# Block 0's recurrence ahead of the router, and the routing's VectorE work spread over two blocks

## The diff under test

Block 0's recurrence is put ahead of most of the router's transposes on TensorE and ahead of their copies on ScalarE. In ScalarE's program the square root for its decay comes before the gate's tanh. The routing's operations on VectorE are interleaved with the rest of block 0 and with block 1, which is written out for that. The matmuls that rank the tokens move behind block 0's MLP. GpSimd normalises blocks 3, 5 and 7, VectorE block 4. The softmax of two values is written with a tanh, so that it needs no exponential, and its sum and reciprocal go. Two weights are loaded into another buffer, and one final silu (`silu_final(0)`) moves to a later place.

```diff
@@ gpsimd
+            for b in (3, 5, 7):
+                pool.wait_ge(shift_done, b // 2 + 1)
+                for t in range(b * BT, (b + 1) * BT):
+                    last = pool.tensor_scalar(xn[:, t, 0:P], x_sb[:, t, :], mv[:, t, 0:1], rstd[:, t : t + 1],
+                                              ALU.subtract, ALU.mult)
+                last.then_inc(xn_done[b], 1)
...
-            pool.wait_ge(weights_ready, 1)
+            pool.wait_ge(weights_ready, 2)
@@ tensor
-            turn_x(0)
             turn_h(0)
-            turn_x(1)
-            for b in range(NB):
-                logits(b)
-                if b + 2 < NB:
-                    turn_x(b + 2)
-                if b == 2:
-                    pe.wait_ge(w_lo_done, 2)
-                    pe.wait_ge(hT_lo_done, 1)
-                    rec_pair(0)
-                if b == 3:
-                    rec_pair(1)
...
-            run_block(0, before=0)
+            pe.wait_ge(w_lo_done, 2)
+            pe.wait_ge(hT_lo_done, 1)
+            rec_pair(0)
+            rec_pair(1)
+            turn_x(0)
+            turn_x(1)
+            pe.wait_ge(t_decay_done, 1)
+            rec_chunk(2, 0, 0)
+            rec_chunk(2, 1, 0).then_inc(pair_done, 1)
+            turn_h(1)
+            logits(0)
...
+            rec_pair(0)
+            logits(4)
+            project(0)
+            turn_x(6)
+            logits(5)
+            pe.wait_ge(w_lo_done, 4)
+            rec_pair(1)
+            turn_x(7)
+            logits(6)
+            logits(7)
+            rec_chunk(2, 0)
+            pe.wait_ge(logits_taken, 1)
+            rec_chunk(2, 1).then_inc(pair_done, 1)
+            pe.wait_ge(sh_lo_done, 1)
+            shared_up(0, 2, 0)
+            turn_h2(0)
+            shared_up(0, 2, 1)
+            mlp_up(0, 2)
+            rank_tokens()
             with pe.Fori(1, FRONT) as b:
                 run_block(b)
@@ scalar
+            rec_decay(0, 0)
+            rec_square(0)
+            root_of_variance(2)
+            take_x(0)
+            rec_root(0)
...
+            silu_table()
+            rec_gate(0, 0)
+            take_x(2)
+            take_x(3)
...
-                act.activation(egap[:, :], gap[:, :], ACT.Exp).then_inc(egap_done, 1)
+                act.activation(egap[:, :], gap[:, :], ACT.Tanh, scale=0.5).then_inc(egap_done, 1)
@@ vector, from the second choice on
             pick(second)
             both_choices()
-            make_rest(1)
+            dve.wait_ge(r1_done, 2)
+            make_h(2)
+            mlp_product(0, 1)
+            scan(1)
+            mlp_product(0, 2)
+            h_lo(2)
+            mlp_product(0, 3)
+            make_y(1)
             take_ranks()
-            make_h2(0)
+            x_lo(1)
             expert_totals()
             count_steps()
+            middle(1)
             round_up()
...
             first_steps()
+            make_decay(2)
             offsets()
-            make_feed(1)
-            share_sum()
+            make_rest(2)
             add_ranks()
+            mark_slots(first)
+            make_h2(1)
+            sum_slots(0)
             first_share()
-            mark_slots(first)
+            mark_slots(second)
+            make_feed(2)
+            sum_slots(1)
             second_share()
-            sum_slots(0)
-            shared_act(0, 0)
-            mark_slots(second)
-            make_h2_lo(0)
-            sum_slots(1)
             whole_slots()
-            shared_act(0, 1)
-            scan(1)
-            make_h(2)
+            make_h2_lo(1)
+            shared_act(1, 0)
+            make_s(0)
+            shared_act(1, 1)
...
             tiles_passed()
-            mlp_product(0, 0)
+            scan(2)
             count_passed()
...
-            with dve.Fori(1, 1 + E // 2) as b:
+            with dve.Fori(2, 1 + E // 2) as b:
                 run_block(b, split=1)
```

More of the change, by code:

```diff
@@ L140, in gated_recurrent_moe_kernel @@
         egap = sb("egap", [P, NT])
-        esum = sb("esum", [P, NT])
         p2 = sb("p2", [P, NT])
@@ L215, in gated_recurrent_moe_kernel @@
         raw_a = carve(rec_room, rec_raw, [P, RC, REC])
-        raw_out = carve(rec_room, rec_raw, [P, REC])
-        raw_down = carve(rec_room, rec_raw, [P, INTER])
+        rec_raw[0] = 2 * RC * BLK
         wa_t = carve(rec_room, rec_raw, [P, RC, REC])
@@ L221, in gated_recurrent_moe_kernel @@
         raw_shared = carve(act_room, act_raw, [P, 3 * P])
+        raw_out = carve(act_room, act_raw, [P, REC])
+        raw_down = carve(act_room, act_raw, [P, INTER])
         room = sb("room", [P, ROOM])
@@ L571, in _ @@
             last.then_inc(wT_done, 1)
-            router_banks = (bytok, pair[2][:, 0, :])
+            router_banks = [(bytok, pair[2][:, 0, :])[b % 2 or b > 4] for b in range(NB)]
+            router_free = (0, 0, 1, 2, 3, 4, 6, 7)
             logits_ps = pair[2][:, 1, 0 : NT * E].rearrange("p (t e) -> p t e", e=E)
@@ L580, in turn_x @@
                 if b >= 2:
-                    pe.wait_ge(router_xT_taken, b - 1)
+                    pe.wait_ge(router_xT_taken, router_free[b])
                 for k in range(BT):
-                    last = pe.transpose(router_banks[b % 2][:, k * P : (k + 1) * P], xn[:, b * BT + k, 0:P], ident[:, :])
+                    last = pe.transpose(router_banks[b][:, k * P : (k + 1) * P], xn[:, b * BT + k, 0:P], ident[:, :])
                 last.then_inc(router_xT_done, 1)
@@ L597, in turn_h, with rec_chunk @@
                 last.then_inc(hT_done, 1)
-            def rec_chunk(n, c):
+            def rec_chunk(n, c, bank=None):
                 w = (2 * RC, 0, RC)[n] + c
-                return split_product(pair[n][:, c, :], w_hi[:, w, :], w_lo[:, w, :], hT_hi[:, :], hT_lo[:, :])
+                return split_product(pair[n if bank is None else bank][:, c, :], w_hi[:, w, :], w_lo[:, w, :], hT_hi[:, :], hT_lo[:, :])
             def rec_pair(n, b=None):
@@ L613, in project @@
                 pe.wait_ge(y_done, b + 1)
-                if not (isinstance(b, int) and b == 0):
+                if isinstance(b, int) and b == 0:
+                    pe.wait_ge(router_xT_taken, 5)
+                else:
                     pe.wait_ge(shared_done, b)
@@ L633, in turn_h2 @@
                 pe.wait_ge(h2_done, b + 1)
+                pe.wait_ge(ranks_taken, 1) if not isinstance(b, int) else None
                 for k in range(BT):
@@ L699, in rank_tokens, with run_block @@
                 pe.wait_ge(chosen_done, 1)
-                pe.wait_ge(hT_lo_done, 2)
+                pe.wait_ge(hT_lo_done, 3)
                 pe.matmul(turned[:, 0 : E * NT], below[:, :], every, start=True, stop=True)
                 pe.matmul(turned[:, E * NT :], ones[:, :], every, start=True, stop=True).then_inc(ranks_done, 1)
-            def run_block(b, ahead=2, before=1, projected=0):
+            def run_block(b, ahead=2, projected=0):
                 if not projected:
                     project(b)
-                after = b if before else None
-                if not before:
-                    pe.wait_ge(wT_taken, 2)
@@ L713, in run_block @@
                 if ahead:
                     pe.wait_ge(hT_lo_done, b + 2)
[L715 to L738, removed]
@@ L739, in run_block @@
-                mlp_up(b, ahead)
+                    rec_pair(0, b)
+                    rec_pair(1, b)
+                    rec_pair(2, b)
+                shared_up(b, ahead, 0)
+                mlp_down(b - 1, lambda: turn_h2(b))
+                shared_up(b, ahead, 1)
+                mlp_up(b, ahead)
+            turn_h(0)
+            pe.wait_ge(w_lo_done, 2)
+            pe.wait_ge(hT_lo_done, 1)
+            rec_pair(0)
+            rec_pair(1)
             turn_x(0)
-            turn_h(0)
@@ L743, in _ @@
             turn_x(1)
-            for b in range(NB):
-                logits(b)
-                if b + 2 < NB:
-                    turn_x(b + 2)
-                if b == 2:
-                    pe.wait_ge(w_lo_done, 2)
-                    pe.wait_ge(hT_lo_done, 1)
-                    rec_pair(0)
-                if b == 3:
-                    rec_pair(1)
[L754 to L762, removed]
-            turn_h(1)
+            pe.wait_ge(t_decay_done, 1)
+            rec_chunk(2, 0, 0)
+            rec_chunk(2, 1, 0).then_inc(pair_done, 1)
+            turn_h(1)
+            logits(0)
+            turn_x(2)
+            logits(1)
+            turn_x(3)
+            logits(2)
+            pe.wait_ge(out_loaded, 32)
+            pe.wait_ge(t_gate_done, 1)
@@ L764, in _ @@
+            turn_weights(banks[0], columns(raw_out, RC)).then_inc(wT_done, 1)
+            turn_weights(banks[1], columns(raw_down, IC)).then_inc(wT_done, 1)
+            turn_x(4)
             pe.wait_ge(mlp_loaded, 32)
@@ L767, in _ @@
             turn_weights(banks[3], [raw_mlp[:, IC + c, :] for c in range(IC)]).then_inc(wT_done, 1)
-            pe.wait_ge(wT_taken, 1)
-            run_block(0, before=0)
```

(163 more changed lines are left out.)

## What the kernel has to compute

```python
def rmsnorm(x, w):  return x * rsqrt(mean(x * x) + 1e-6) * w
def scan(x_in, a):  # along the tokens of a batch
    new = a_t * state + sqrt(1 - a_t * a_t + 1e-8) * x_t

xn = layernorm(x)
# s: recurrent layer, then an MLP
h = rmsnorm(xn, ln1_w)
x_in = h @ w_in.T                            # 256 wide
gate = sigmoid(h @ w_gate.T)
a = sigmoid(a_param + x_in @ w_a.T)
s = xn + (gate * scan(x_in, a)) @ w_out.T
h2 = rmsnorm(s, ln2_w)
s = s + silu(h2 @ w_mlp_gate.T) * (h2 @ w_mlp_up.T) @ w_mlp_down.T   # 512 wide
# g: 8 experts, the best 2 of a token, and a shared expert
top_v, top_i = top_k(xn @ gate_w, 2);  top_p = softmax(top_v)
expert_out = sum over the two of top_p * (silu(xn @ Wg[e]) * (xn @ Wu[e]) @ Wd[e])   # 352 wide
shared = silu(xn @ Sg) * (xn @ Su) @ Sd      # 176 wide
out = x + s * silu(expert_out + shared)
```

## Where the time went without the edit

| what | before |
|---|---|
| time, median of 3 runs | 375.08 us (375.05 to 378.15) |
| the profiled execution | 376.06 us, its span 374.3 us |
| TensorE busy | 344.4 us (92%) |
| VectorE busy | 242.9 us (65%) |
| ScalarE busy | 226.9 us (61%) |
| GpSimd busy | 172.0 us (46%) |
| TensorE busy in 0 to 70 us, its granted clock | 50.26 us, 0.78 |
| VectorE busy in 0 to 70 us | 51.48 us |
| TensorE busy in 70 to 118 us, its granted clock | 47.70 us of 48, 1.00 |

### One profiled run, no edit

One profiled execution on the slowest core, in us unless ns is written; L12 is line 12 of the kernel. 1 busy time (PEld: TensorE's weight loads), 2 busy tenths in 40 slices (PEclk: granted clock), 3 DMA queues, 4 the chain that ended last, 5 costly groups with the idle time before them and its releaser, 6 DMA issues.

```text
span 374.3 us, 7588 instructions
## 1 busy us (share of the span) xinstructions
PE 344.4 (92%) x2246; PEld 314.4 (84%) x2247; DVE 242.9 (65%) x596; ACT 226.9 (61%) x493; POOL 172.0 (46%) x175
## 2 busy tenths in 40 slices
PE   1898666999999999998999999999999999999894
PEld 1787544888888888887999999999999999988784
DVE  4954969769787887869455454545455455348576
ACT  2797382596867678594555555555555555575761
POOL 6000002878888887850244444444444444552350
PEclk9859695999999999999999999999999999999998
DMA  8999900141413811112022222222222222139993
GB/s 210 315 242 196 174 11 10 36 121 37 127 39 112 272 43 43 36 51 49 21 59 72 63 67 57 71 57 71 57 70 57 58 70 57 38 53 214 180 131 114
DMA packets 43059, 35.14 MB, mean 94 GB/s; under 512 B 5424, under 2 KB 39008, under 8 KB 43024
## 3 DMA queue, kind: packets, MB, share of 16 engines
q1 hardware_dynamic: 34416, 20.22, 24.0%
q0 software_dynamic: 7808, 14.17, 15.5%
q10 hardware_dynamic: 816, 0.52, 0.5%
HBM read 19.16 MB, written 16.78 MB: 96 GB/s over the span
## 4 chain that ended last, share of the span: by engine, by line
PE 72%; DVE 10%; DMA 6%; ACT 6%; issue 4%; SPq 0%; POOL 0%; ACTq 0%; DVEq 0%; POOLq 0%
PE pair L811 13%; PE pair L545 7%; PE pair L802 6%; PE pair L794 6%; PE pair L547 6%; PE pair L796 6%; PE pair L795 6%; PE pair L546 6%; DMA results<-moved 4%; PE bytok L678 4%; PE bytok L644 3%; PE turned L776 2%; PE pair L589 2%; PE bytok L618 2%; DMA room<-in_L_attn_x_dram 2%
## 5 line engine op out<-in xcount | busy, mean ns | idle before, releaser
L480 POOL DMA_INDIRECT slots<-xn,slot_i x64 | 81.7, 1277 | 74.6 <-DVE slot_i L1372 55.4
L503 POOL DMA_INDIRECT moved<-state,room x71 | 68.2, 960 | 97.0 <-DVE state L1589 97.0
L1581 DVE TENSOR_TENSOR act_e<-rec_room,pair 128x352 f32<-128x352 f32 x71 | 37.0, 521 | 45.1 <-ACT rec_room L1075 45.1
L811 PE MATMUL pair<-wd_sb,rec_room 128*128 x426 | 59.0, 274 | 0.7 <-ACT rec_room L1079 0.7
L1079 ACT ACTIVATE rec_room<-pair 128x384 f32<-128x384 f32 x71 | 34.9, 492 | 37.7 <-PE pair L802 37.7
L811 PEld LDWEIGHTS pair<-wd_sb,rec_room 128*128 128x128 f32 x426 | 56.4, 191 | 0.9 <-issue 0.9
L1075 ACT ACTIVATE rec_room<-pair 128x352 f32<-128x352 f32 x71 | 32.9, 464 | 32.0 <-PE pair L796 30.3
L794 PE MATMUL pair<-up_hi,part_hi 128*128 x142 | 52.0, 366 | 0.0
L796 PE MATMUL pair<-up_hi,part_lo 128*128 x142 | 45.8, 323 | 0.0
L795 PE MATMUL pair<-up_lo,part_hi 128*128 x142 | 45.6, 321 | 0.0
L971 ACT ACTIVATE act_room<-pair 128x512 f32<-128x512 f32 (+1 forms) x48 | 28.7, 597 | 22.5 <-PE pair L547 21.5
(11 more groups left out here) (182 smaller groups left out, 722.1 us busy)
## 6 DMA issues: line engine op xcount, KB each, us to landing
room<-slots SPq DMA_DIRECT2D x71, 65.0 KB, 1.8
slots<-results SPq DMA_DIRECT2D x10, 455.0 KB, 10.9
results<-moved POOLq DMA_DIRECT2D x6, 512.0 KB, 8.4
room<-in_L_attn_x_dram SPq DMA_DIRECT2D x8, 256.0 KB, 4.6
results<-in_L_ffn_Wg_dram SPq DMA_DIRECT2D x8, 176.0 KB, 3.1
results<-in_L_ffn_Wu_dram SPq DMA_DIRECT2D x8, 176.0 KB, 3.6
moved<-state,room POOLq DMA_INDIRECT x71
wd_sb<-in_L_ffn_Wd_dram SPq DMA_DIRECT2D x2, 512.0 KB, 6.4
```

Source lines behind the costliest of these rows:

```text
L480: pool.indirect_dma_start(slots, bass.IndirectOffsetOnAxis(ap=slot_i[:, c, t : t + 1], axis=0), xn[:, t, 0:ROW], None).then_inc(scattered[ ...
L503: pool.indirect_dma_start(moved, bass.IndirectOffsetOnAxis(ap=x_tile[:, t % RING, P : P + 1].bitcast(I32), axis=0), y_tile[:, t % 4, :], N ...
L811: last = pe.matmul(pair[2][:, 1, 0:P], actT[:, j % 2, c * P : (c + 1) * P], wd_flat[:, bass.ds(e * (EC * P) + c * P, P)], start=(c == 0), ...
L1581: dve.tensor_tensor(act_e[:, j % 2, 0:I], silu_e[:, j % 2, :], pair[j % 2][:, 1, 0:I], ALU.mult).then_inc(e_act_done, 1)
```

## Expected

Bound by a chain through all engines up to the second projection, then TensorE nearly full until the experts. 13.6 - 6 = 7.6 us, less about 2.5 us, puts the experts about 5 us later: 379.8 us, range 372.5 to 385.5.

## Timing with the edit

Change in run time: +2.1%.

| what | before | after |
|---|---|---|
| time, median | 376.45 us (4 runs, 375.05 to 378.15) | 384.23 us (4 runs, 382.34 to 385.53) |
| ratio after to before | | 1.0211, 95% interval 1.0178 to 1.0245 |
| span of the profiled execution | 374.3 us | 383.8 us |
| granted clock over the span | 0.955 | 0.950 |
| second projection (block 1) starts | 72.58 us | 64.72 us |

A forecast was written before the change was run, and what follows sets the result against it.

The forecast's parts named there:

- 13.6 us for the slots: Routing's last operations stand in block 1 behind its feed, so slots are known near 75.5 us, 13.6 us later.
- 6 us of slack: Before, tiles asked for at 166.84 us, about 2.5 us to land, TensorE starting at 175.46 us: 6 us spare.
- 2.5 us for the last scatters: Last of GpSimd's 64 scatters run while VectorE is quiet, taking about 2.5 us off the experts' delay.
- The first projection: Block 0's recurrence comes forward, so the projection at 41.78 us, behind 3.21 us idle, should start near 38 us.
- the second, put near 63 us: Block 1's projection: 25 us after the first in place of 30.8 us, so 9 to 10 us earlier.
- TensorE's idle stretch: TensorE idles some 14 us ahead of the experts, waiting for the scatters.
- The time from the second projection to the known slots: In block 1: feed starts 9.0 us after the projection, lasts 1.22 us, routing's last operations follow; some 12.5 us.
- the rest of the kernel: From the experts' start on, the kernel was to keep its length.

## Review

### Why the prediction had the direction right and the size too small

The prediction said that the kernel would be slower, because the early blocks gain time but the slots of the tokens become known later, and GpSimd's scatters, which the experts wait for, start later with them. It forecast 379.8 us, 4.7 us above the 375.08 us that it started from; measured were 384.23 us against 376.45 us, 7.8 us above, ratio 1.0211. The traces agree on where the loss arises: TensorE starts on the experts 9.29 us later, and the forecast for that was 5.1 us (13.6 us for the slots, less 6 us of slack, less 2.5 us for the last scatters).

**The main cause: the experts wait for scatters that start 15 us later.** In the trace before, the first scatter starts at 62.41 us; after, at 77.45 us. TensorE idles 14.35 us until the first tile lands and starts on the experts at 184.75 us where it had started at 175.46 us. Runs on the chip settle it. With the scatters alone held back to 77.73 us in the kernel before, the time was 2.4% above before (1.6 to 3.2%). With scatters that wait for no routing the changed kernel took 369.06 us, 1.6% under the kernel before (375.65 us there), while the kernel before with the same edit took 375.10 us, no measurable change. And with the last part of the routing run in one piece in the changed kernel the slots were known 5.4 us earlier and the time was 374.6 us, level with before.

**What held, with its size.** The first projection, put near 38 us, came at 39.10 us; the second, put near 63 us, at 64.72 us. The slots were put 13.6 us later and came 14.54 us later. The slack of the scatters before was put at 6 us, with 2.5 us for a tile to land; a tile took 1.84 us to land after (1.97 us in the run with the scatters held back), which makes it 6.78 us.

**What came near by luck.** TensorE's idle stretch was put at some 14 us and was 14.35 us, but both of its ends were off by over 4 us. The prediction took the second projection 9 to 10 us earlier and let the later blocks keep their length, so that the last block would end near 166 us; it ended at 170.41 us, 4.8 us earlier than before. The second projection was 7.86 us earlier, and the third only 5.61 us (87.52 us for 93.13 us): with block 1's VectorE work among the routing's operations TensorE took 22.80 us from the one to the other where it had taken 20.55 us. The tile was put near 180.5 us and was there at 184.75 us. The time from the second projection to the known slots was put at 12.5 us and was 11.93 us, by two errors too: the feed (VectorE's product that the scan works on) was put 9.0 us behind the projection and stood 10.15 us behind it, and behind the feed's end 0.56 us of routing were left, not 2.3 us.

**The step that failed** is the term "less about 2.5 us because the last scatters run while VectorE is quiet", taken off the delay of the experts' start. From first to last the scatters took 102.86 us before and 104.02 us after: 1.16 us more in place of 2.5 us less. That is 3.7 us of the 4.2 us by which the forecast for the experts' start fell short; 0.9 us for the slots and 0.5 us to the first scatter add to it, 0.8 us more slack and 0.1 us less to the load take from it. VectorE was quiet from 171.76 us on, for the last seven scatters only, one each 1.26 us, and this saved nothing: before, the last six took 0.95 to 1.01 us each as well, beside VectorE's work on a block. What lengthens a scatter is some of VectorE's operations and not others. The timeline after shows it, first GpSimd's scatters, then VectorE at the same time:

```profile
101.88 0.96 POOL L487 DMA_INDIRECT slots<-xn,slot_i  x1 [0.30 <-issue]
103.14 3.56 POOL L487 DMA_INDIRECT slots<-xn,slot_i  x1 [0.30 <-issue]
107.00 1.60 POOL L487 DMA_INDIRECT slots<-xn,slot_i  x1 [0.30 <-issue]
108.92 0.96 POOL L487 DMA_INDIRECT slots<-xn,slot_i  x1 [0.30 <-issue]
```

```profile
101.50 0.69 DVE L1268 TENSOR_TENSOR results<-bytok,results 128x512 f32 x1
102.10 0.67 DVE L1256 TENSOR_TENSOR act_room<-act_room,pair 48x512 f32<-48x512 f32 x1
102.70 0.86 DVE L1193 TENSOR_SCALAR h_tok<-xn,r 128x128 f32 x4
103.48 2.45 DVE L1220 TENSOR_TENSOR_SCAN state<-decay,carry,rec_room 128x512 f32<-128x512 f32 x2
105.85 0.66 DVE L1262 TENSOR_TENSOR act_room<-act_room,pair 128x512 f32<-128x512 f32 x1
106.43 0.24 DVE L1226 TENSOR_SCALAR carry<-state,keep 128x2 f32<-128x2 f32 x1
106.56 1.22 DVE L1228 SCALAR_TENSOR_TENSOR rec_room<-rec_room,state 128x1024 f32<-128x1024 f32 x1
```

The scatter at 101.88 us takes 0.96 us beside two operations that read one operand from PSUM (`bytok`, `pair`). The next takes 3.56 us when a block's two scans run, and the one behind it 1.60 us beside the operation at 106.56 us; the scans and that operation read two operands from SBUF. The scans of five blocks fall among the scatters before and of five after; with the routing in one piece only those of four do, and the scatters took 99.19 us. The scans aren't all: the second scatter after (78.99 us) took 2.83 us beside VectorE's work on the experts' weights, which reads two operands from SBUF too. No run changed these operations alone, so which of them lengthens a scatter, and by how much, is read from the traces. The time of a row of scatters is to be worked out from the VectorE operations that it covers, and not from where it ends. The Trainium skill, page "SBUF — State Buffer", section "Who interferes with whom", says that a VectorE instruction with two SBUF inputs contends with a GpSimd instruction that reads SBUF; this trace agrees, with 3.56 us against 0.96 us.

**A second term, left out: TensorE comes back at half its clock.** The prediction let the rest of the kernel, from the experts' start on, keep its length. After 14.35 us of idle time TensorE was granted 0.50 of its clock from 184.7 to 192 us, the 1.2 GHz level, and 1.00 after. Windows of the trace after (us, busy us and instructions of PE, PEld, DVE, ACT and POOL, granted clock, DMA share, GB/s):

```profile
170.00:184.70 14.70, 0.41 (x2) 0.00 (x0) 1.76 (x3) 0.60 (x1) 8.73 (x10) 0.67 0.17 53
184.70:192.00 7.30, 6.55 (x24) 6.15 (x25) 2.12 (x6) 2.31 (x7) 0.00 (x0) 0.50 0.26 57
192.00:200.00 8.00, 8.00 (x64) 8.00 (x63) 4.01 (x11) 4.17 (x11) 2.87 (x3) 1.00 0.15 42
```

Before, the same stretch ran at the full 2.4 GHz:

```profile
175.50:183.00 7.50, 6.33 (x41) 5.63 (x41) 3.93 (x11) 3.76 (x11) 0.15 (x1) 1.00 0.00 0
```

From the first tile's transpose to the fifth's it is 8.52 us after and 6.63 us before, so the restart costs about 1.9 us; in the run with the scatters held back it came after 6.92 us of idle time, again at a granted 0.50 at first, and the same stretch took 7.33 us. In the total it hardly shows against the kernel before (199.05 us against 198.84 us from the experts' start to the end). Against the changed kernel without a restart it does: that part took 197.45 us with scatters that wait for no routing and 197.53 us with the routing in one piece. Why it is over 1 us shorter there than before was not isolated. The Trainium skill, page "TensorE: Matmul & The Clock Gate", section "What's actually happening", has 1.2 GHz as the state of an idle array; the trace agrees, with the granted 0.50 after the idle stretch.

**How the 14.54 us came about**, from the two timelines: the experts of all tokens are chosen 6.40 us later (57.42 us for 51.02 us), as the logits now stand among block 1's products. From there to the copy of the ranks it takes 7.16 us in place of 1.22 us, since the ranking matmuls were moved behind block 0's MLP and the copy behind three more of its products, a scan and the gate. The remaining operations take 12.07 us in place of 9.87 us, as block 1's stand among them. The prediction named only the last of the three; its sum was near because it placed that last piece by block 1's feed. Of these, only the last was tested on the chip: in one piece the remaining operations took 6.25 us, less than before the change too. The other two, 6.40 us and 5.94 us of the 14.54 us, are read from the traces.

GpSimd's normalisations are no cause: they are slow, but the transpose of block 7 starts at 43.69 us, long after its last normalisation ends at 32.57 us, and the changed kernel with scatters that wait for no routing still has them and is faster than the kernel before.

### What to carry to other kernels

Before the work of one phase is spread out to fill another engine's gaps, look at what the last operation of that phase starts, and how much slack that has. Here a list of some thirty small VectorE operations, off TensorE's path, held the start of 100 us of scatters with 6.8 us of slack; the change was worth 6 us without the scatters' wait, and with it TensorE stood idle for 14 us where it had not before. An operation that releases a long transfer may have to go ahead of work for the engine that looks like the bottleneck. Here, putting the end of the routing first made the time from TensorE's second projection to its third 5.9 us longer and the kernel 9.6 us faster than with the work spread out; that brought it level with the kernel before (374.6 us against 375.65 us), not ahead of it by more than the runs can tell.

### What the runs showed of the hardware

GpSimd takes 3.12 to 4.22 us to normalise a block, four operations of 128x128 float32 with two scalars per partition. In the kernel before VectorE takes 1.11 us for the same four and ScalarE 1.64 us in its own form. GpSimd's ran beside VectorE's work; what they take alone no run shows. Timeline after, GpSimd:

```profile
14.43 3.31 POOL L482 TENSOR_SCALAR xn<-room,mv,rstd 128x128 f32<-128x128 f32 x4 [7.43 <-DVE shift L1147]
21.46 3.12 POOL L482 TENSOR_SCALAR xn<-room,mv,rstd 128x128 f32<-128x128 f32 x4 [3.72 <-DVE shift L1147]
28.35 4.22 POOL L482 TENSOR_SCALAR xn<-room,mv,rstd 128x128 f32<-128x128 f32 x4 [3.77 <-DVE shift L1147]
```

An indirect DMA issued by GpSimd occupies it for 0.96 us in most cases, with 0.30 us before the next; beside VectorE's scans and the operations behind them one took 3.84 us (kernel before, 63.93 us). The 64 of them took 99 to 104 us here beside the blocks' work.
